# Four layers on one core: six gain pieces in the first attention, eight in the second, the last gain parked in DRAM, the row maxima in a PSUM place of their own, a merged opening, and one table set for exponential and logarithm

## The chip, the cores and the metric

The kernel runs on one core of one Trainium2 chip. The metric is the device time of one execution in microseconds (us), given as the median of three runs. Beside it stands one profiled execution, whose trace is what the rows below are read from.

## The reference, cut to what matters

`x` is 4 x 256 tokens of 256 features. Four layers follow each other, each of an attention part and a feed-forward part, and each part is preceded by a condition. The condition multiplies `silu`-like `x * sigmoid(x)` work by a factor, here called the gain. It is computed from a side input `k` (4 x 256 x 256), a per-channel decay and a bonus `u`, by one scan forward in time and one backward:

```python
decay = exp(-exp(w)) * (0.5 + 0.5 * tf)           # tf = sigmoid(sum(cond))
ek  = exp(min(k, 30));  ekv = ek * k
nf, df = forward scan of ekv, ek                   # a = a * decay + ekv_t
nb, db = the same scans backward in time
euk = exp(min(u + k, 30))
num = nf + nb - ekv + euk * k
den = df + db - ek + euk
gain = (num / max(den, 1e-8)) * (0.8 + 0.2 * tf)
```

There are eight conditions (two for each layer). None of their gains depends on `x`, so all of them can be computed at any time before they are used. Layer 0 is a causal attention of 16 heads of 16 with ternary weights, then a gated low-rank sum; layer 1 a windowed attention of 16 heads of 128, then 64 routed experts; layer 2 an attention over the batch, then 64 routed experts; layer 3 an attention of 16 heads of 16 with low-rank weights, then a ternary feed-forward part.

## The kernel before, in words

The features are on the partitions (`xT`, `hT`: 128 x 2 x 1024), the gains lie in `m.gain` with room for `CONDS` = 4 conditions, condition `i` in place `i % 4`. A gain is made by the class `Gains` in two **pieces**, one for each half of the features, so there are sixteen pieces. A piece is a list of `STEPS` = 15 steps on VectorE (`Gains.vector`) and ScalarE (`Gains.scalar`). On VectorE it has eight scans forward (L222), eight backward (L248), five operations of 1024 columns (L231, L234, L254, L259, L261) and four of 256 (L239). On ScalarE it has eight scalings of a scan's state (L288), an exponential (L293), and the reciprocal of the denominator as `Relu`, `Ln`, `Exp` (L276, L279, L282). The reciprocal of a piece is taken while the next piece's forward scans run; the operations of step 4 and later wait for it (`seed`).

Pieces run alone or **hosted**. `Gains.alone` has a block of its own. In a hosted stage (`beside`) the attention hands out the steps evenly over its slots: slot `s` takes the steps from `s * steps // SLOTS` to `(s + 1) * steps // SLOTS`, behind the slot's own work on each engine.

The order of the program is written out by hand, as blocks that all engines enter and leave together, and waits on semaphores inside them:

1. `load_constants`: 14 loads on SyncE's queue, waited for. Then the weights of layer 0 are started.
2. `gains.prepare(True, 0)`: the side input `kT` is loaded, `ek`, `ekv` and the decays are made, and SyncE fills the two DRAM buffers of the routed experts with zeros (28 transfers of 512 KB) and waits for them. Then pieces 0 and 1 run alone.
3. Layer 0: `attention_small_heads` hosts pieces 2 to 5 in 36 slots, layer 1: `attention_wide_heads` hosts pieces 6 to 13 in 70 slots.
4. After layer 1's experts a second `Gains` loads `kT` again, prepares again, and runs pieces 14 and 15 alone. Then comes layer 2.
5. Layer 3's attention is `attention_small_heads` again, hosting nothing.

`attention_small_heads` works on pairs of heads, one pair a slot. TensorE makes the scores twice: straight (L634), from which VectorE takes the row maxima (L748 in layer 0, L750 in layer 3) five slots ahead (`LEAD`), and turned (L642), with the maxima subtracted through an extra row of `q`, from which ScalarE takes the exponentials (L712). Everything else passes through one PSUM bank, `spare`, as **jobs** in a fixed order, one at a time, since each job waits for the reader of the one before it:

```python
if n >= 1:
    wait_read(pe, jobs[n - 1][2:])
bank = spare
```

The jobs are the projections k, q (L593) and v (L589), the turning of the four maxima of a group of heads (`rows`: TensorE L578, read by ScalarE L671, placed into `q` by a transfer L562) and the turning back of the result (`back`: L582, read by VectorE L733, L734). In layer 0 VectorE reads k and q (L681) and ScalarE v (L677), in layer 3 ScalarE reads k and q (L684) and VectorE v (L676).

In `attention_wide_heads` a slot is one head of one batch element: VectorE takes the maxima (L1115) and the bias (L1117), ScalarE the exponential (L1046), VectorE the reciprocal of its sum (L1121), ScalarE the scaling (L1060), TensorE turns it (L1004). VectorE also rotates the projections (L1104, L1106). Behind it come the hosted steps.

## Time and profile before

| | |
|---|---|
| median of 3 runs | 1712.79 us (1710.78 to 1727.09) |
| the profiled execution | 1704.38 us, its span 1703.1 us |
| mean granted TensorE clock | 0.835 |
| busy share of the span | TensorE 62%, VectorE 58%, ScalarE 36%, GpSimd 21% |
| operations of tables on ScalarE (ACT_TABLE_LOAD) | 1.283 us each, in all stages |
| opening up to the first operation of layer 0 | 99.85 us |
| layer 0's attention | 131 to 302 us |
| layer 1's attention | 398 to 835 us |
| second preparation and pieces 14, 15 | 1005 to 1064 us |
| layer 3's attention | 1475 to 1608 us |

Times in the trace count from the start of the span, which is the profiled execution's time but for 1.3 us. No engine bounds the whole; each stage has a chain of its own, and the stages follow each other without overlap, so that what one of them loses or gains moves all behind it.

### The profile page before, as it was taken

How to read it: one execution, taken by the hardware profiler on the slowest of the kernel's cores; microseconds unless marked ns; L12 is line 12 of the kernel's file. 1: busy time of each engine (PE TensorE's matmuls, PEld its weight loads, DVE VectorE, ACT ScalarE, POOL GpSimd, SP SyncE). 2: the span in 40 equal slices, each digit the busy share in tenths (PEclk: the TensorE clock that was granted, in tenths of full speed). 3: DMA queues.
4: the chain of work that ended last, by engine and by line, in shares of the span. 5: the costliest groups of instructions: out<-in, count | busy, mean ns of one | idle time of the engine just before them, and what ended most of it. 6: DMA issues, size and time to landing. Idle time of an engine off the chain costs nothing. (4 is left out here: it accounts for less than half of the span.)

```text
span 1703.1 us, 17508 instructions
## 1 busy us (share of the span) xinstructions
PE 1061.4 (62%) x5548; PEld 675.4 (40%) x5548; DVE 981.6 (58%) x1992; ACT 619.4 (36%) x1376; POOL 350.0 (21%) x288
## 2 busy tenths in 40 slices
PE   0027665388888888887486730515166785788865
PEld 0013433333455454554245530203055574555433
DVE  1654777425888898787373247574944432244256
ACT  1322557101566555657323414101022220144343
POOL 0000000002222222220006700340067771000022
PEclk9996889579999999999688975757579987799787
DMA  8300000300000100000237740006067775100000
GB/s 338 127 0 2 2 3 1 124 0 7 25 13 13 38 1 13 1 1 1 70 136 258 277 182 0 1 0 229 12 178 226 233 224 179 50 2 3 1 1 25
DMA packets 46493, 127.50 MB, mean 75 GB/s; under 512 B 8387, under 2 KB 14235, under 8 KB 44195
## 3 DMA queue, kind: packets, MB, share of 16 engines
q1 hardware_dynamic: 35651, 94.91, 16.2%
q0 software_dynamic: 10752, 31.47, 5.6%
q8 instruction: 46, 0.75, 0.2%
q14 instruction: 44, 0.36, 0.1%
HBM read 94.77 MB, written 31.85 MB: 74 GB/s over the span
## 5 line engine op out<-in xcount | busy, mean ns | idle before, releaser
L1253 POOL DMA_INDIRECT l_moe_got<-routed_rows,l_moe_get x96 | 99.4, 1036 | 248.3 <-DVE l_moe_get L1514 219.5
L1079 POOL TENSOR_TENSOR l_attn_k<-tok 128x512 f32<-128x512 f32 x32 | 51.6, 1613 | 368.5 <-DVE tok L1106 368.5
L1319 PE MATMUL l_moe_banks<-l_moe_xsT,l_moe_wt 128*88 128x128 f32 (+1 forms) x768 | 111.1, 293 | 0.0
L1528 DVE CAST l_moe_put<-l_moe_got 64x1 uint32<-64x1 f32 (+1 forms) x128 | 19.3, 151 | 155.9 <-ACT l_moe_half L1422 98.6
L1262 POOL DMA_INDIRECT routed_out<-l_moe_y,l_moe_put x96 | 95.8, 998 | 41.2 <-issue 23.2
L1319 PEld LDWEIGHTS l_moe_banks<-l_moe_xsT,l_moe_wt 128*88 128x88 f32 (+1 forms) x768 | 100.8, 184 | 0.5 <-issue 0.4
L1415 ACT ACTIVATE l_moe_xsT<-l_moe_banks 128x256 f32<-128x256 f32 x96 | 36.7, 383 | 176.5 <-PE l_moe_banks L1308 175.8
L1046 ACT ACTIVATE l_attn_probs<-l_attn_banks,l_attn_bias 128x128 f32<-128x128 f32 (+1 forms) x128 | 52.6, 417 | 116.7 <-DVE l_attn_bias L1117 116.6
L248 DVE TENSOR_TENSOR_SCAN gains_f<-gains_dec,gains_f 128x256 f32<-128x256 f32 x128 | 89.2, 756 | 0.3
L1106 DVE TENSOR_TENSOR tok<-l_attn_banks,l_attn_sin 64x512 f32<-64x512 f32 x128 | 88.1, 688 | 1.7
L1308 PE MATMUL l_moe_banks<-ident,l_moe_got 128*128 128x128 f32 x192 | 44.2, 315 | 68.2 <-DMA l_moe_got<-routed_rows,l_moe_get 67.8
L750 DVE TENSOR_REDUCE l_attn_top<-l_attn_banks 128x2 f32<-128x512 f32 x64 | 41.3, 687 | 75.9 <-PE l_attn_banks L634 75.5
L1079 POOL TENSOR_TENSOR l_attn_q<-tok 128x512 f32<-128x512 f32 x32 | 46.0, 1437 | 173.8 <-DVE tok L1106 173.8
L634 PE MATMUL l_attn_banks<-l_attn_k,l_attn_q 16*128 16x256 f32 (+1 forms) x512 | 76.0, 420 | 5.0 <-DVE l_attn_top L750 3.9
L1004 PE MATMUL l_attn_banks<-ident,l_attn_probs 128*128 128x128 f32 x192 | 37.2, 308 | 62.7 <-ACT l_attn_probs L1060 62.6
L288 ACT ACTIVATE gains_f<-gains_f,gains_rest 128x255 f32<-128x255 f32 x128 | 56.1, 503 | 46.0 <-DVE gains_f L222 46.0
L642 PE MATMUL l_attn_banks<-l_attn_q,l_attn_k 32*128 32x256 f32 (+1 forms) x512 | 72.0, 402 | 0.7 <-ACT l_attn_probsT L712 0.7
L984 PE MATMUL l_attn_banks<-hT,l1a_w_k 128*128 128x512 f32 x128 | 66.1, 644 | 6.1 <-PEq L315 6.1
L319 ACT ACT_TABLE_LOAD x8 | 10.3, 1283 | 161.2 <-PEq L1228 47.5
L222 DVE TENSOR_TENSOR_SCAN gains_f<-gains_dec,gains_ekv 128x256 f32<-128x256 f32 x64 | 50.1, 835 | 31.5 <-remote 30.8
L1328 PE MATMUL l_moe_banks<-l_moe_wt,l_moe_inner 128*64 128x256 f32 (+1 forms) x256 | 64.8, 416 | 1.2 <-DVE l_moe_inner L1532 1.2
L1004 PEld LDWEIGHTS l_attn_banks<-ident,l_attn_probs 128*128 128x128 f32 x192 | 24.0, 152 | 103.9 <-ACT l_attn_probs L1060 91.4
(334 smaller groups left out, 2703.5 us busy)
## 6 DMA issues: line engine op xcount, KB each, us to landing
l_moe_wt<-in_l_w_e SPq DMA_DIRECT2D x64, 304.0 KB, 3.6
l_moe_wt<-in_l_w_e SPq DMA_DIRECT2D x32, 512.0 KB, 5.2
routed_out<-gains_first_zeros SPq DMA_DIRECT2D x28, 512.0 KB, 14.1
l_moe_wt<-routed_out SPq DMA_DIRECT2D x8, 1024.0 KB, 4.8
l_moe_wt<-routed_out SPq DMA_DIRECT2D x8, 768.0 KB, 6.0
gains_kT<-in_fsideT SPq DMA_DIRECT2D x2, 1024.0 KB, 6.4
l1a_w_q<-in_l_w_q SPq DMA_DIRECT2D x4, 512.0 KB, 5.3
l1a_w_k<-in_l_w_k SPq DMA_DIRECT2D x4, 512.0 KB, 6.9
```

The lines of the kernel that those rows point to most:

```text
L248: last = dve.tensor_tensor_scan(state, decay, state, 0.0, ALU.mult, ALU.add)
L288: last = act.activation(state, state, ACT.Copy, scale=self.rest[:, i, ct, b:b + 1])
L634: last = pe.matmul(straight[:, i % 3, cols], q[of, b % 2, g, nt * P:(nt + 1) * P], k[of, b % 2, g, 0:cols.stop - cols.start], start=not ca ...
L642: last = pe.matmul(turned[:, i % 3, cols], k[of, b % 2, g, nt * P:(nt + 1) * P], q[of, b % 2, g, queries], start=not causal, stop=not caus ...
L984: last = pe.matmul(into, w[:, g % 2, ct, n * P:(n + 1) * P], m.hT[:, ct, t], start=ct == 0, stop=ct == CT - 1)
L1004: last = pe.transpose(turned[:, n * P:(n + 1) * P], probs[:, i % 2, n * P:(n + 1) * P], m.ident[:, :])
L1079: pool.tensor_tensor(qk["qk".index(kind)][:, u % 2, h, :], straight[:, n % 2, :], crossed[:, n % 2, :], ALU.add).then_inc(s_pos, 1)
L1106: last = dve.tensor_tensor(pair(crossed[dst, r % 2, :]), pair(x[src, :]), sin[src, :].unsqueeze(1).broadcast_to([64, 2, T]), ALU.mult)
L1253: pool.indirect_dma_start(got[:, u % RING, :], None, routed.rows, bass.IndirectOffsetOnAxis(ap=get[:, u:u + 1], axis=0)).then_inc(gathered ...
L1262: pool.indirect_dma_start(routed.out, bass.IndirectOffsetOnAxis(ap=put[:, u:u + 1], axis=0), y[:, u % STORES, :], None).then_inc(scattered ...
L1319: last = pe.matmul(banks[0:rows_i, 2 + u % 2, n * P:(n + 1) * P], wt[:, u % ring, at:at + rows_i], xsT[:, u % 2, ct, :], start=ct == 0, st ...
L1328: last = pe.matmul(banks[of, 6 + u % 2, 0:C], of_inner[0:n_down, u % 2, of], wt[0:n_down, u % ring, w_in + e * C:w_in + (e + 1) * C], star ...
```

## The change

- `load_constants` is gone. A stage `Arrivals` issues all opening loads in the block of `prepare`: first the four that the preparation needs (`kT`, `ones`, `wu`, `condT`), then the other eleven and the weights of layer 0, then the zero fills. The engines wait for the first four (`early`) only. The others are waited for in a block after the first pieces (`arrive`), the fills in a block after layer 0 (`clear`).
- Pieces 0 and 1 run in the block of `prepare`, right behind the preparation (`alone` is gone).
- Layer 0's attention hosts six pieces (2 to 7), layer 1's the last eight (8 to 15).
- The last condition's gain (pieces 14, 15) stays in the scratch tile `zv`; SyncE writes it to DRAM (`last_gain`) from inside layer 1's attention, and waits for it there. It is loaded into place 0 of `m.gain` in a block after layer 2's first condition, and waited for in a block after layer 2's experts. The second `Gains` is gone.
- ScalarE loads the table set `natural_log_exp_and_others` by hand ahead of pieces and in both hosting attentions. `Exp` of the reciprocal moves from step 2 to step 3, the scalings from steps 1 to 4 to steps 2, 4, 5, 6.
- In `attention_small_heads` (both layers) the maxima are no longer a job: they are turned into the free half of the bank of `weighed`, behind the scores of each odd step (`turn_maxima`), guarded by semaphores of their own. The `back` jobs of the first three batch elements move from steps 10 and 11 to steps 11 and 15 of their batch element.

```diff
+EXP_AND_LN = "natural_log_exp_and_others"
...
+        self.first = [(side, "fsideT"), (m.ones, "ones"), (m.wu, "wu"), (m.condT, "condT")]
+        self.rest = [(m.xT, "xT"), (m.ident, "ident"), (m.ident_b, "ident_b"), (m.mask_causal, "mask_causal"),
...
+    def issue(self, sp, weights):
+        for tile, name in self.first:
+            sp.dma_start(tile[:], self.d[name]).then_inc(self.early, 16)
+        for tile, name in self.rest:
+            sp.dma_start(tile[:], self.d[name]).then_inc(self.late, 16)
+        for (tile, source), loaded in zip(weights.pairs, weights.loaded):
+            sp.dma_start(tile, source).then_inc(loaded, 16)
+        sp.wait_ge(self.zeroed, 1)
+        n = self.m.routed_1.clear(sp, self.zeros, self.d["null_1"], self.filled)
+        n += self.m.routed_2.clear(sp, self.zeros, self.d["null_2"], self.filled)
...
+    def spill(self, sp):
+
+        for ct in range(CT):
+            sp.wait_ge(self.s_gain, self.SPILL + ct - self.counted + 1)
+            sp.dma_start(self.m.last_gain[:, ct, :], self.zv[:, :]).then_inc(self.spilled, 16)
+        sp.wait_ge(self.spilled, 16 * CT)
...
                     act.activation(ek[:, :, :], ek[:, :, :], ACT.Exp).then_inc(ek_ready, 1)
+                    act.preload_act_table_set(EXP_AND_LN)
+                    for step in range(self.steps()):
+                        self.scalar(act, step)
...
+                    into = self.zv[:, t] if q >= self.SPILL else self.m.gain[:, i % CONDS, ct, t]
...
+            if p > self.SPILL:
+                dve.wait_ge(self.spilled, 16 * (p - self.SPILL))
...
-        if k < 3 and n:
+        if k in (0, 1, 3) and n:
...
-        if 1 <= k < 5 and inside:
+        if k in (2, 4, 5, 6) and inside:
...
-            jobs += [(first + 2 * PAIRS + 2 + nt, 1, "back", b, nt) for nt in range(2)]
-        jobs += [(2 * g - 3, 1, "rows", g // GROUPS, g % GROUPS) for g in range(groups)]
+            jobs += [(first + 2 * PAIRS + 2 + (nt if b == B - 1 else 1 + 4 * nt), 1, "back", b, nt) for nt in range(2)]
...
+                def turn_maxima(g):
+
+                    pe.wait_ge(s_top, HG * (g + 1))
+                    if g >= 3:
+                        pe.wait_ge(s_kept, g - 2)
+                    if g:
+                        pe.wait_ge(s_maxima_read, g)
+                    for nt in range(2):
+                        last = pe.transpose(maxima[:, nt * P:(nt + 1) * P], top[:, g % 2, nt, :], m.ident[:, :])
+                    last.then_inc(s_maxima, 1)
...
+                    pe.wait_ge(s_maxima_read, min(g + 3, groups))
...
+                    if step % 2 and 0 <= (step + 3) // 2 < groups:
+                        turn_maxima((step + 3) // 2)
                     do_jobs(step, 1)
...
+                        act.activation(rows[:, g % 2, :], maxima, ACT.Copy).then_inc(s_maxima_read, 1)
...
+                beside.spill(sp)
...
-                gains.prepare(True, 0)
-                gains.host(2).alone()
-                w.arrive()
+                gains.prepare(0, 2, arrivals, w)
+                arrivals.arrive(w)
                 layer0(nc, m, d, w, gains)
+                arrivals.clear()
...
-            with Gains(nc, m, d, "gains4") as gains:
-                gains.prepare(False, 14)
-                gains.host(2).alone()
...
-                              beside=gains.host(4))
+                              beside=gains.host(6))
...
+                sp.dma_start(m.gain[:, 0], m.last_gain).then_inc(back, 16)
```

What stands on VectorE in layer 0's attention, around its slots 0 to 4 (maxima, then the readers of k and q, then the hosted steps). Before:

```order
68 L748 TENSOR_REDUCE l_attn_top<-l_attn_banks 128x1 x12
69 L222 SCALAR_TENSOR_TENSOR gains_f<-gains_dec,gains_ekv 128x256 x2
70 L748 TENSOR_REDUCE l_attn_top<-l_attn_banks 128x1 x4
71 L681 TENSOR_TENSOR l_attn_k<-l_attn_banks,inv_row 128x512
72 L222 SCALAR_TENSOR_TENSOR gains_f<-gains_dec,gains_ekv 128x256 x2
73 L222 SCALAR_TENSOR_TENSOR gains_f<-gains_dec,gains_ek 128x256 x2
74 L748 TENSOR_REDUCE l_attn_top<-l_attn_banks 128x1 x4
75 L681 TENSOR_TENSOR l_attn_q<-l_attn_banks,inv_row 128x512
76 L222 SCALAR_TENSOR_TENSOR gains_f<-gains_dec,gains_ek 128x256 x2
77 L748 TENSOR_REDUCE l_attn_top<-l_attn_banks 128x1 x8
```

And now:

```order
66 L803 TENSOR_REDUCE l_attn_top<-l_attn_banks 128x1 x12
67 L277 SCALAR_TENSOR_TENSOR gains_f<-gains_dec,gains_ekv 128x256 x4
68 L803 TENSOR_REDUCE l_attn_top<-l_attn_banks 128x1 x4
69 L732 TENSOR_TENSOR l_attn_k<-l_attn_banks,inv_row 128x512
70 L277 SCALAR_TENSOR_TENSOR gains_f<-gains_dec,gains_ek 128x256 x4
71 L803 TENSOR_REDUCE l_attn_top<-l_attn_banks 128x1 x4
72 L732 TENSOR_TENSOR l_attn_q<-l_attn_banks,inv_row 128x512
73 L803 TENSOR_REDUCE l_attn_top<-l_attn_banks 128x1 x4
74 L304 SCALAR_TENSOR_TENSOR gains_f<-gains_dec,gains_f 128x256 x4
```

Between one slot's maxima and the next stand two or three steps now, where one or two stood: 98 steps are handed out over the 36 slots instead of 68.

What stands on TensorE in the same attention at a slot that has a group's maxima to turn, with the semaphores it waits for. Before:

```order
315 L634 MATMUL l_attn_banks<-l_attn_k,l_attn_q 128x128 x2
316 L642 MATMUL l_attn_banks<-l_attn_q,l_attn_k 128x256 x2
317 L634 MATMUL l_attn_banks<-l_attn_k,l_attn_q 128x256 x2
318 L642 MATMUL l_attn_banks<-l_attn_q,l_attn_k 128x128 x2
319 L578 MATMUL l_attn_banks<-ident,l_attn_top 4x128 [waits l0_attn_top,l0_attn_job_read_by_dve]
320 L578 MATMUL l_attn_banks<-ident,l_attn_top 4x128
321 L589 MATMUL l_attn_banks<-l0a_t_v,l0a_xq 128x256 [waits l0_attn_job_read_by_act]
```

And now:

```order
313 L684 MATMUL l_attn_banks<-l_attn_k,l_attn_q 128x128 x2
314 L692 MATMUL l_attn_banks<-l_attn_q,l_attn_k 128x256 x2
315 L684 MATMUL l_attn_banks<-l_attn_k,l_attn_q 128x256 x2
316 L692 MATMUL l_attn_banks<-l_attn_q,l_attn_k 128x128 x2
317 L643 MATMUL l_attn_banks<-ident,l_attn_top 4x128 [waits l0_attn_maxima_read,l0_attn_kept,l0_attn_top]
318 L643 MATMUL l_attn_banks<-ident,l_attn_top 4x128
319 L628 MATMUL l_attn_banks<-l0a_t_v,l0a_xq 128x256 [waits l0_attn_job_read_by_dve]
```

The place is the same; the turning of the maxima no longer waits for VectorE to have read this slot's job, and the job behind it no longer waits for ScalarE to have read the maxima.

What stands on ScalarE in layer 1's attention where the first hosted piece has its logarithm. Before:

```order
224 L1067 ACTIVATE l_attn_q<-l_attn_banks 128x256
225 L279 ACT_TABLE_LOAD
226 L279 ACTIVATE gains_seed<-gains_seed,gains_eps 128x1024
227 L288 ACTIVATE gains_f<-gains_f,gains_rest 128x255 x2
228 L282 ACT_TABLE_LOAD
229 L282 ACTIVATE gains_seed<-gains_seed 128x1024
230 L288 ACTIVATE gains_f<-gains_f,gains_rest 128x255 x2
231 L1046 ACTIVATE l_attn_probs,l_attn_total<-l_attn_banks,l_attn_bias 128x128
```

And now:

```order
226 L1125 ACTIVATE l_attn_q<-l_attn_banks 128x256
227 L337 ACTIVATE gains_seed<-gains_seed,gains_eps 128x1024
228 L347 ACTIVATE gains_f<-gains_f,gains_rest 128x255 x2
229 L1104 ACTIVATE l_attn_probs,l_attn_total<-l_attn_banks,l_attn_bias 128x128
230 L1104 ACTIVATE l_attn_probs,l_attn_total<-l_attn_banks,l_attn_bias 128x256
```

Both table loads are gone and the exponential has moved behind the next slot's work. In the whole program 54 table loads stood, and 20 stand now: 16 of the 17 in this attention, 8 of the 9 in layer 0's, a net 3 of the 7 in the opening and all 7 of the second preparation and its pieces are gone.

## Rows read from the trace of the kernel before

**Rows 1.** The page, part 1: busy us (share of the span) xinstructions.

```profile
PE 1061.4 (62%) x5548; PEld 675.4 (40%) x5548; DVE 981.6 (58%) x1992; ACT 619.4 (36%) x1376; POOL 350.0 (21%) x288
```

**Rows 2.** Timeline, opening: start, us, engine line op [idle before <-releaser].

```profile
20.22 1.23 DVE L179 TENSOR_SCALAR gains_ek<-gains_kT 128x2048 f32<-128x2048 f32 x1 [7.76 <-DMA gains_kT<-in_fsideT]
...
21.48 1.91 ACT L171 ACTIVATE gains_ek<-gains_ek 128x2048 f32<-128x2048 f32 x1 [4.64 <-DVE gains_ek L179]
...
23.50 2.29 DVE L191 TENSOR_TENSOR gains_ekv<-gains_ek,gains_kT 128x2048 f32<-128x2048 f32 x1 [0.72 <-ACT gains_ek L171]
56.55 2.44 DVE L222 TENSOR_TENSOR_SCAN gains_f<-gains_dec,gains_ekv 128x256 f32<-128x256 f32 x4 [30.76 <-remote]
...
76.39 1.22 DVE L231 SCALAR_TENSOR_TENSOR gains_z<-gains_z,gains_seed 128x1024 f32<-128x1024 f32 x1 [2.23 <-ACT gains_seed L282]
...
94.88 1.23 DVE L231 SCALAR_TENSOR_TENSOR gains_z<-gains_z,gains_seed 128x1024 f32<-128x1024 f32 x1 [6.11 <-ACT gains_seed L282]
...
99.85 2.29 DVE L427 TENSOR_REDUCE l_ternary_part<-l_w_qk 128x1 f32<-128x2048 f32 x1 [0.77 <-PEq L479]
```

**Rows 3.** DMA issues by line: count, KB each, median us to landing.

```profile
routed_out<-gains_first_zeros SPq DMA_DIRECT2D x28, 512.0 KB, 14.1
...
xT<-in_xT SPq DMA_DIRECT2D x1, 1024.0 KB, 4.8
...
routed_rows<-l_moe_gate SPq DMA_DIRECT2D x2, 512.0 KB, 3.4
```

**Rows 4.** Windows: stretch, length, busy us (x) of each engine, PEclk, DMA, GB/s.

```profile
0.00:56.00 56.00, 0.56 (x2) 0.50 (x2) 4.83 (x12) 6.37 (x7) 1.15 (x5) 1.00 0.92 353
...
56.50:99.10 42.60, 0.00 (x0) 0.00 (x0) 33.97 (x50) 20.83 (x28) 0.00 (x0) 1.00 0.00 0
...
159.00:302.00 143.00, 91.77 (x952) 53.64 (x948) 109.38 (x236) 84.51 (x156) 0.00 (x0) 0.86 0.01 2
398.00:835.00 437.00, 365.94 (x1280) 212.43 (x1280) 357.83 (x664) 244.55 (x657) 97.60 (x64) 0.93 0.03 11
...
1475.00:1608.00 133.00, 111.50 (x976) 69.08 (x976) 48.81 (x88) 57.52 (x127) 0.00 (x0) 0.91 0.01 2
```

**Rows 5.** Waits, 131 to 302 us: waiter <- releaser: total us, times, longest.

```profile
DVE l_attn_top L748 <- PE l_attn_banks L634: 40.9, 22, 5.1
...
PE l_attn_banks L578 <- DVE l_attn_q L681: 7.4, 4, 1.9
PE l_attn_banks L578 <- DVE l_attn_k L681: 7.3, 3, 2.7
...
PE l_attn_banks L593 <- ACT l_attn_rows L671: 6.1, 6, 1.7
```

**Rows 6.** Waits of VectorE, 398 to 835 us.

```profile
DVE l_attn_rtot L1121 <- ACT l_attn_probs L1046: 50.3, 35, 5.7
```

**Rows 7.** Timeline around one logarithm and one exponential of a hosted piece.

```profile
691.86 1.28 ACT L279 ACT_TABLE_LOAD   x1
...
699.09 0.17 DVE L1121 RECIPROCAL l_attn_rtot<-l_attn_total 128x2 f32<-128x2 f32 x1 [5.73 <-ACT l_attn_probs L1046]
```

**Rows 8.** Timeline, from layer 1's experts to layer 2.

```profile
1005.42 1.28 ACT L165 ACT_TABLE_LOAD   x1 [24.77 <-PEq L1228]
...
1008.07 0.33 SPq L148 DMA_DIRECT2D gains_kT<-in_fsideT  x1
...
1059.99 1.67 DVE L239 SCALAR_TENSOR_TENSOR gain<-gains_zv,gains_minus,gains_z 128x256 f32<-128x256 f32 x4
1063.71 1.28 ACT L319 ACT_TABLE_LOAD   x1 [6.34 <-PEq L479]
```

**Rows 9.** Waits of TensorE, 1470 to 1610 us (layer 3's attention).

```profile
PE l_attn_banks L593 <- ACT l_attn_rows L671: 5.6, 6, 1.2
PE l_attn_banks L589 <- ACT l_attn_rows L671: 3.9, 4, 1.2
...
PE l_attn_banks L578 <- DVE tok L734: 3.6, 3, 1.4
```

146 lines of the change are left out of this document (82 added, 64 removed).

## The prediction

> **What bounds the kernel now.** I read the page first. Its first part [rows 1] shows TensorE busy for 62% of the span and VectorE for 58%, so no engine bounds the whole. The stages do not overlap, so what counts is which wait ends last in each stage that the change touches. I went through the timeline of the opening, then through a table of windows with one row a stage, then through the lists of waits inside the three attentions, and last through the timeline between layer 1's experts and layer 2.
>
> The opening takes 99.85 us until layer 0's first operation [rows 2]. VectorE has `ekv` at 25.8 and its first scan starts at 56.55, after 30.76 us of idle time put down to "remote": these are the 28 zero fills, the queue moving 353 GB/s in that stretch [rows 4]. Pieces 0 and 1 take 42.5 us alone, of which VectorE is busy 34.0 [rows 4]; the rest are waits for ScalarE's seed, 2.23 and 6.11 us of them in two places [rows 2]. Each seed is `Ln` and `Exp` with a table load of 1.28 us ahead of each (one such load is in [rows 7]).
>
> In layer 0's attention (159 to 302 us are its 36 hosting slots) VectorE is busy 109.4 of 143 us and TensorE 91.8 [rows 4]. They wait for each other: VectorE 40.9 us for straight scores, TensorE in short pieces for the one PSUM bank that all jobs share [rows 5].
>
> In layer 1's attention VectorE is busy 358 and TensorE 366 of 437 us [rows 4]. VectorE has one notable wait, for ScalarE's exponential: 50.3 us in 35 waits [rows 6]. Some 0.98 of each is the plain way there and back. The long ones, up to 5.73 us, come right behind a table load and a logarithm [rows 7].
>
> Between layers 1 and 2 the second preparation and pieces 14 and 15 stand alone from 1005.4 to 1063.7 us [rows 8].
>
> **The opening: about -46 us.** `kT` is now the first transfer at about 0.7 us. The first transfer of the queue before, 1 MB as well, took 4.8 us [rows 3], and the three small ones behind it are issued about 0.5 us apart, so I put their arrival at 6.0. From there ScalarE sets the pace: two small exponentials (0.5 together), a table load, the sigmoid (0.2), a table load and `ek` of 1.91, which is 5.2 us. Of these only `ek` stood behind `kT`'s arrival before. Then comes `ekv` of 2.29 [rows 2], so that with the ways between engines the first scan starts at about 13.7 instead of 56.55: -42.9. The two pieces follow in the same block. With both table loads gone the seed of piece 0 is made within the 4.8 us of the next forward scans (1.15 + 1.15 + 0.9 + 1.06), so the 2.23 us wait goes; of the 6.11 us wait 2 x 1.28 goes. That is -4.8. The semaphores of the merged block are cleared before the next one: +0.8 or so. Sum: -46.9, rounded to -46. The fills stay behind the work: the queue moves the same 19.8 MB in the first 56 us [rows 4], which end at 57 as before, while layer 0's first operation stands at about 53 and waits for the transfers ahead of the fills only. The block of `prepare` does wait for the last fill to be issued; since a fill lands 14.1 us after its issue [rows 3], that is at about 43, ten us under cover. If that cover were gone (no queue depth) the end would be at 57, +4. Range of the term: -40 to -48. The added block `clear` behind layer 0: +0.7.
>
> **Layer 0's attention: about +12 us.** Two pieces more are two times 17.0 us of VectorE (33.97 for two [rows 4]): 109.4 + 34.0 = 143.4 us of work where 143 us passed. VectorE becomes the bound. A slot is then 1.15 us of maxima, 0.68 of a job in most, and 2.72 hosted steps of about 1.2 instead of 1.89, 4.4 us in all, against the 2.5 us that TensorE is busy per slot (91.8 in 36) and some 3.3 us from one slot's first maximum to the next slot's scores. So the 40.9 us wait mostly fills with hosted work. What idle time stays: about 3.4 us at the tail (the last seed has no cover: relu, log and exponential, against 4.4 before), a few us in the first slots, before TensorE and VectorE are in step, and some tenths in slots with two steps and no job. I take 13 us: 156.5 instead of 143, +13.5. The edit of the maxima helps here too: 7.4 + 7.3 us of TensorE's waits at L578, and 6.1 behind L671, are of the job chain [rows 5]. But TensorE is no longer what VectorE waits for, so in the 36 slots I count that relief as already in the 13 us. Ahead of them, in the eight slots that host nothing, it is worth one link: -1.5. ScalarE gets 2 x 8.4 us of work and loses 8 table loads (10.3 us), a small sum that has room. Range: idle of 4 us (+3) to 27 us, most of what there is now (+25).
>
> **Layer 1's attention: about -18 us, and +3.5 for the spill.** The number of pieces is the same; 16 table loads and the bunching of four steps leave ScalarE. I added VectorE's waits at L1121 in the two or three slots at and behind each of the first seven logarithms: 31 us. The longest pair of them, 5.73 [rows 7] and its like at 753 us (5.72), is two loads, the log, the exponential and two scalings in one slot; in the new order only the log and one scaling are left there, and the wait should fall to about 1.2. In the four pieces whose waits are split (1.5 and 1.8) I expect about 2.2 each, for the other two 1.7 and 2.8. Sum 4 x 2.2 + 2 x 4.5 + 1.7 + 2.8 = 22. TensorE is busy 366 of 437 us, so now and then it will be late where VectorE is early; I take 18. Lower bound of the gain: only the loads themselves where they stand in a wait, 14. Upper: 27, all but the floor. The last slot's seed is covered by the output products as before. The spill: SyncE writes 512 KB behind the last operation of VectorE and the block waits for it. A transfer of this size took 3.4 us [rows 3]: +3.5. The first half of the spill has 12 us of slots until `zv` is written again.
>
> Here the Trainium skill ("ScalarE: Activation LUTs", section "Table sets: the hidden batching unit") says that log and exponential share a set, so that a run of both needs one load, and its example counts 2.7 us for a load. The trace has 1.28 us for each. By the page's figure the removed loads in this stage would be worth 43 us instead of 20.5; the measured one stands.
>
> **Between layers 1 and 2: -54.6 us.** Everything from 1005.4 to the table load of layer 2's condition at 1063.71 [rows 8] goes, but for two empty blocks (1 us) and for SyncE: until 1008.07 [rows 8] it is clearing semaphores, which the preparation did not wait for and the empty blocks do. So the condition starts at 1009.1. Bounds: -53 and -57. New blocks: the load of `last_gain` ahead of the projection (+0.5, its 4.8 us of transfer lie under the projection and attention of layer 2), and the wait behind layer 2's experts (+0.4).
>
> **Layer 3's attention: about -10 us.** TensorE is busy 111.5 of 133 us [rows 4] and hosts nothing. Its waits for the reader of the maxima are 5.6 + 3.9 us and for the reader of `back` 3.6 [rows 9], 13.1 together, and each is a place where it would have gone on. Some of it comes back as waits for the maxima of the slot before, since only three straight places exist. I take 10; bounds 4 and 14.
>
> **Sum.** -46 + 0.7 + 12 - 18 + 3.5 - 54.6 + 0.9 - 10 = -111.5. The profiled execution would go from 1704.4 to 1592.9 us. It lies 8.4 us under the median of 1712.8, so for the median I forecast **1601 us**.
>
> **Rivals.**
>
> *The first attention does not absorb its two pieces.* The hosted steps come in lumps, ScalarE's too, and TensorE stands idle longer between them. TensorE's granted clock is 0.86 in these slots [rows 4]. If the sparser stream brings it to half (the 1.2 GHz level), 91.8 us of products become 91.8 x 0.86 / 0.5 = 158, and with the 22 us of waits that do not shrink the slots take 180 instead of 156.5: 1625. For it: VectorE's longer slots. Against it: TensorE stood idle for 51 of the 143 us before, and had 0.86 all the same [rows 4]. The Trainium skill ("TensorE: Matmul & The Clock Gate", "Part 1") has the array fall back to 1.2 GHz when it idles, which is this rival's way. Chance 0.17.
>
> *TensorE still paces the first attention, and is now faster.* If the job chain was what made the slots long, and hosted work fills VectorE's idle time nearly whole, the stage grows by 3, and the second one gains all of 27: 1583. For it: 40.9 us of waits at L748. Against: 143.4 us of work leave no room for less than 143. Chance 0.14.
>
> *The change does not do what it says.* The hand-placed set is lost at an automatic load, so that log and exponential keep switching. That gives back 18 in the wide attention and 5 in the opening: 1624. The instruction order speaks against it, with 20 loads instead of 54. Chance 0.03.
>
> *Slower than before.* One mechanism could do it: in layer 1's attention TensorE's clock of 0.93 falls to the lower level. 366 us of products at 0.93 become 681 at 0.5, so the stage grows by 315 - 71 = 244 us and the kernel ends at 1863. It decides from a mean clock of about 0.62 there: 366 x 0.93 / 0.62 is 549, which is 112 us over 437. Against it: the change takes waits out of this stage, and the clock there was 0.93 with TensorE idle for 71 us [rows 4]. Chance 0.02.
>
> **How the numbers follow.** My forecast has 0.64. Its own spread from the bounds of the terms is about 12 us to either side. The range should leave out 2 in 10: it takes in the second rival's 1583 and reaches to the first one's 1625: 1580 to 1626. All cases but the last are faster by over 1%, which is about what a measurement of this kernel can tell from no change. So 0.97 faster, 0.01 within 1% and 0.02 slower.
>
> **What would show it.** The first scan at about 14 us and the ternary sums at 53. No idle "remote" there. The hosting slots of layer 0 take about 156 us with VectorE busy over 90% of them, and its wait at the straight maxima falls under 12. In layer 1's attention no wait at the reciprocal over 3 us, and the stage 14 us shorter with the spill. The condition of layer 2 follows within 4 us of the experts. In layer 3's attention the waits behind the reader of the maxima are gone, 123 us. The prediction is wrong if layer 0's attention grows by more than 25 us, or if the waits in layer 1's attention come back as waits of VectorE for TensorE.

## The result and the profile after

The changed kernel takes **1576.89 us** (median, 1572.53 to 1590.67) against 1713.62 us (1710.78 to 1727.09) on the same chip: a ratio of 0.9202, with a 95% interval of 0.9127 to 0.9277. The forecast was 1601 with a range of 1580 to 1626. The direction was right, the size was too small, and the time fell 3 us below the range. The profiled execution took 1572.53 us (span 1571.2) where the working had 1592.9.

The page's part 1 after, against [rows 1]:

```profile
PE 1045.5 (67%) x5542; PEld 665.0 (42%) x5546; DVE 975.2 (62%) x1980; ACT 568.1 (36%) x1337; POOL 350.4 (22%) x288
```

The work of the engines hardly changes, only ScalarE has 51 us less, 45 of which are table loads (54 before, 19 after). So the 132 us that the span lost come from waits and from work that stood alone, and have to be looked for by stage. The stages are cut at the sigmoids of the eight conditions; the first one is the opening with layer 0's ternary weights.

```
stage, from one sigmoid to the next (us)   before    after  difference  forecast
start to layer 0's condition               113.04    66.11    -46.9      -46
layer 0's attention, output, clear         215.46   225.06     +9.6      +12.7
layer 0's mixture                           65.75    65.86     +0.1        0
layer 1's attention with the spill         448.68   434.54    -14.1      -14.5
layer 1's experts, the gap behind them     222.08   166.40    -55.7      -54.6
layer 2's attention                         99.12   100.11     +1.0      +0.5
layer 2's experts                          298.43   298.38     -0.1      +0.4
layer 3's attention                        162.39   138.41    -24.0      -10
the rest                                    78.15    76.33     -1.8        0
```

Layer 3's attention makes 14 of the 20 us that the working missed. The rest is small: 3.1 in layer 0, 0.9 in the opening, 1.1 in the gap (a table load of 1.28 us that was not counted), and 1.8 behind layer 3's attention, where the change does nothing and a second execution of the changed kernel had 78.3 us again.

The opening after, against [rows 2], in the timeline:

```profile
9.61 1.91 ACT L222 ACTIVATE gains_ek<-gains_ek 128x2048 f32<-128x2048 f32 x1
...
13.95 1.27 DVE L277 TENSOR_TENSOR_SCAN gains_f<-gains_dec,gains_ekv 128x256 f32<-128x256 f32 x2
...
47.38 1.22 DVE L286 SCALAR_TENSOR_TENSOR gains_z<-gains_z,gains_seed 128x1024 f32<-128x1024 f32 x1 [3.55 <-ACT gains_seed L340]
...
52.90 2.29 DVE L473 TENSOR_REDUCE l_ternary_part<-l_w_qk 128x1 f32<-128x2048 f32 x1 [1.33 <-PEq L131]
```

The first scan is at 13.95 (13.7 was forecast), the ternary sums at 52.90 (53), and the wait for the last seed is 6.11 - 2 x 1.28 = 3.55, as worked out. In the windows that answer to [rows 4], with the engines in the order TensorE, its weight loads, VectorE, ScalarE, GpSimd (the opening, layer 0's slots with the last hosted steps, layer 1's attention, layer 3's attention from its first maximum to the last product):

```profile
0.00:52.90 52.90, 0.59 (x2) 0.50 (x2) 38.88 (x63) 23.23 (x32) 1.15 (x5) 1.00 0.96 374
109.60:264.00 154.40, 103.65 (x946) 59.99 (x944) 142.04 (x286) 88.22 (x172) 0.00 (x0) 0.75 0.01 2
357.00:790.00 433.00, 358.91 (x1280) 208.63 (x1280) 360.11 (x666) 224.88 (x644) 97.30 (x64) 0.94 0.05 16
1370.90:1480.60 109.70, 100.68 (x968) 65.60 (x968) 48.63 (x88) 56.53 (x125) 0.00 (x0) 0.97 0.01 3
```

The queue is 0.96 busy while the pieces run: the fills now lie beside work. Layer 0's slots take 154 us (156.5 was forecast, 143 before), and VectorE is busy 92% of them. TensorE's granted clock there is 0.75, where it had 0.86. The waits that answer to [rows 5] and [rows 6], of layer 0's and of layer 1's attention:

```profile
DVE l_attn_top L803 <- PE l_attn_banks L684: 20.6, 12, 3.4
...
DVE l_attn_rtot L1179 <- ACT l_attn_probs L1104: 30.6, 33, 1.9
```

VectorE's wait for straight scores in layer 0 halved, from 40.9 us to 20.6, but did not fall under the 12 that the prediction named. In layer 1 the wait behind a logarithm is at most 1.9 us now (5.73 in [rows 7]), and the sum of these waits fell by 19.7, where 22 were worked out. What the spill costs stands in the timeline at that stage's end. The last product on VectorE ends at 778.07, and the next issue of SyncE comes 5.2 us later:

```profile
776.40 1.67 DVE L295 SCALAR_TENSOR_TENSOR gains_zv<-gains_zv,gains_minus,gains_z 128x256 f32<-128x256 f32 x4
778.11 0.32 SPq L173 DMA_DIRECT2D last_gain<-gains_zv  x1
783.27 0.34 SPq L522 DMA_DIRECT2D l2f_w_g<-in_l_w_g  x1
```

In a version without the spill (below) the same distance is 2.45 us (750.72 to 753.17), so the spill costs 2.7 there, not 3.5. The stage as a whole was no shorter without it (435.4 us against 434.5), so those 2.7 us are seen in the timeline alone. Between layers 1 and 2, where [rows 8] had two pieces, the experts' last sum ends at about 955 and the condition follows:

```profile
952.74 1.28 DVE L1641 TENSOR_TENSOR xT<-xT,l_moe_banks 128x512 f32<-128x512 f32 x2 [0.50 <-PE l_moe_banks L1444]
957.97 2.00 ACT L365 ACTIVATE l_cond_sig<-xT 128x1024 f32<-128x1024 f32 x2 [28.53 <-PEq L525]
```

No table load stands ahead of this sigmoid, and none was foreseen to go: 1.3 us more than forecast.

**Layer 3's attention.** One turn of the maxima before, in the timeline (L578 the turn, L750 the maxima of the next pair, L712 the exponentials, L671 ScalarE's copy of the turned maxima, L593 the next projection):

```profile
1527.63 0.38 PE L578 MATMUL l_attn_banks<-ident,l_attn_top 128*4 128x128 f32 x2
1527.73 1.29 DVE L750 TENSOR_REDUCE l_attn_top<-l_attn_banks 128x2 f32<-128x512 f32 x2 [2.72 <-PE l_attn_banks L634]
1527.79 1.09 ACT L712 ACTIVATE l_attn_probsT<-l_attn_banks 128x512 f32<-128x512 f32 x2 [0.29 <-PE l_attn_banks L642]
1528.76 0.36 ACT L671 ACTIVATE l_attn_rows<-l_attn_banks 4x256 f32<-4x256 f32 x1
...
1529.17 1.99 PE L593 MATMUL l_attn_banks<-hT,l3a_w_qk 128*128 128x256 f32 x8 [1.16 <-ACT l_attn_rows L671]
...
1532.27 1.29 DVE L750 TENSOR_REDUCE l_attn_top<-l_attn_banks 128x2 f32<-128x512 f32 x2 [3.25 <-PE l_attn_banks L634]
```

and the same turn after (L643, L805, L632, L775):

```profile
1413.74 0.38 PE L643 MATMUL l_attn_banks<-ident,l_attn_top 128*4 128x128 f32 x2
1413.84 1.29 DVE L805 TENSOR_REDUCE l_attn_top<-l_attn_banks 128x2 f32<-128x512 f32 x2 [2.72 <-PE l_attn_banks L684]
...
1413.96 1.89 PE L632 MATMUL l_attn_banks<-hT,l3a_w_qk 128*128 128x256 f32 x8
1414.87 0.36 ACT L775 ACTIVATE l_attn_rows<-l_attn_banks 4x256 f32<-4x256 f32 x1
...
1416.96 1.29 DVE L805 TENSOR_REDUCE l_attn_top<-l_attn_banks 128x2 f32<-128x512 f32 x2 [1.83 <-PE l_attn_banks L684]
```

Before, the projection needs the bank that the turned maxima are in, so it stands behind ScalarE's copy, and the copy stands behind two exponentials. After, it follows the turn at once. The distance from one pair of maxima to the next is 4.54 us before and 3.12 after, 1.4 us at this place. A whole batch element of eight slots, with the same products in it, before and after:

```profile
1544.85:1574.79 29.94, 25.04 (x249) 15.87 (x248) 12.24 (x23) 14.24 (x32) 0.00 (x0) 1.00 0.01 2
```

```profile
1428.11:1453.76 25.65, 24.09 (x249) 15.98 (x248) 12.14 (x22) 14.11 (x32) 0.00 (x0) 1.00 0.01 3
```

It is 4.29 us shorter at the same clock of 1.00, though TensorE's idle time in it shrank by only 3.34 (4.90 to 1.56). The other 0.95 us stood in its busy time.

### The profile page after: what moved, and what is told of

It reads as the page before. It is cut to its first block and busy times, and to the rows that moved or that the text cites. A ratio compares the mean times of both kernels' runs of the same rounds, so it can differ in the third digit from the quotient of the medians.

```text
span 1571.2 us, 17417 instructions
## 1 busy us (share of the span) xinstructions
PE 1045.5 (67%) x5542; PEld 665.0 (42%) x5546; DVE 975.2 (62%) x1980; ACT 568.1 (36%) x1337; POOL 350.4 (22%) x288
## 5 line engine op out<-in xcount | busy, mean ns | idle before, releaser
L805 DVE TENSOR_REDUCE l_attn_top<-l_attn_banks 128x2 f32<-128x512 f32 x64 | 41.3, 687 | 60.3 <-PE l_attn_banks L684 59.9
L692 PE MATMUL l_attn_banks<-l_attn_q,l_attn_k 32*128 32x256 f32 (+1 forms) x512 | 78.0, 430 | 0.7 <-ACT l_attn_probsT L761 0.7
L1366 PEld LDWEIGHTS l_moe_banks<-ident,l_moe_got 128*128 128x128 f32 x192 | 23.0, 153 | 102.1 <-DMA l_moe_got<-routed_rows,l_moe_get 97.2
L1035 PE MATMUL l_attn_banks<-l1a_w_v,hT 128*128 128x512 f32 x128 | 61.4, 602 | 0.0
## 6 DMA issues: line engine op xcount, KB each, us to landing
routed_out<-arrivals_zeros SPq DMA_DIRECT2D x28, 512.0 KB, 14.8
```

The lines of the kernel that those rows point to most:

```text
L692: last = pe.matmul(turned[:, i % 3, cols], k[of, b % 2, g, nt * P:(nt + 1) * P], q[of, b % 2, g, queries], start=not causal, stop=not caus ...
L1035: last = pe.matmul(into, m.hT[:, ct, u % 2 * HALF + n * P:u % 2 * HALF + (n + 1) * P], w_v[:, g % 2, ct, :], start=ct == 0, stop=ct == CT - 1)
L1366: last = pe.transpose(banks[:, 4 + u % 2, ct * P:(ct + 1) * P], got[:, u % RING, ct * P:(ct + 1) * P], m.ident[:, :])
```

## Experiments

Twelve runs; stages are cut as above. A stage whose code is the same in two kernels differed by up to 5 us in most places (layer 2's experts 297.3 to 302.0), and by more in the attentions of layers 0 and 3, which is a point of its own below. Stages are read from one execution each, medians from four.

**The maxima alone.** The kernel before with the attention function of the changed one, without its table set.

```diff
-        jobs += [(2 * g - 3, 1, "rows", g // GROUPS, g % GROUPS) for g in range(groups)]
+                    if step % 2 and 0 <= (step + 3) // 2 < groups:
+                        turn_maxima((step + 3) // 2)
```

> The kernel before with one part of the change alone: the maxima have a place and a semaphore of their own, and the two turns back are three slots further apart (both in the attentions of layer 0, still with four hosted pieces, and layer 3). Theory A (in layer 3 the products behind each turn of the maxima stood waiting for ScalarE's copy, some 1.4 us at each of about fifteen places, and the stage's end gains from TensorE's clock): layer 3's stage, from the sigmoid of its first condition to that of its second, falls from 162.4 to 138.4 us as in the full change, by 24. In layer 0 the same chain paced the slots, so that stage falls too, by 8 to 14, since VectorE has only 109 us of work in 143. All in all -32 to -38: about 1678 us. Rival B (layer 3's extra gain is something else than this edit, say the state of the clock in that one execution): layer 3's stage falls by 10 to 14 and the kernel ends near 1692.

Measured: 1676.93 us, ratio 0.9823 (0.9747 to 0.9899). Layer 3's stage took 141.6 us (-20.8), layer 0's 204.9 (-10.6). Theory A holds: this edit makes layer 3's gain, and it pays in layer 0 too, where the prediction gave it 1.5 us. Ahead of the turn at layer 3's end, where the kernel before had a granted clock of 0.52, this one had 1.00.

**The turns back as before.** The changed kernel with `(nt if b == B - 1 else 1 + 4 * nt)` again `nt`.

> The changed kernel with the two turns back of each batch element in neighbouring slots again, as in the kernel before; the maxima keep their own place. Theory A: the place of the maxima is what counts. A turn back that waits for VectorE's reading of the one ahead costs TensorE up to 1.4 us for each of three elements in each of two attentions: +1 to +5 us in all, layer 3's stage at 139 to 142. Rival C (the spreading of the turns back made most of layer 3's unexpected gain): layer 3's stage at 147 or more, the kernel +12 or more.

Measured: 1585.88 us, 9 above the changed kernel, ratio 0.9270 (0.9189 to 0.9351), so the intervals overlap. Layer 3's stage took 139.7 us (+1.3), layer 0's 230.4 (+5.3). Theory C falls. The rest of the profiled execution's 17 us stood in stages that this edit doesn't touch.

**Four and ten pieces.** `gains.host(6)` and `gains.host(8)` as `host(4)` and `host(10)`.

> The changed kernel with the pieces split as before between the two attentions that come first, but with all of them hosted: layer 0's hosts four (not six), layer 1's ten (not eight). Theory A: layer 0's stage loses what two pieces cost it. If VectorE bounds it with six pieces (134 of 144 us busy) and the chain of TensorE and VectorE with four, it falls by 20 to 26 us, from 225 to about 202. Layer 1's attention has some 65 us in which VectorE is idle and takes 34 us more of its work: if half of that fits into the idle time it grows by 17, if a slot grows by all of it by 34, plus room for ScalarE. Net -8 to +12 us, most likely +3. Rival: the wide attention absorbs nearly all (grows by under 10), and the kernel is 12 us or more faster than the changed one.

Measured: 1575.91 us, the same as the changed kernel. Layer 0's stage took 193.5 us (-31.5), layer 1's 461.9 (+27.4). VectorE's work for two pieces is 34.0 us [rows 4], so neither attention takes much of a hosted piece into its idle time: 15.8 us for a piece in the one, 13.7 in the other. TensorE's clock moved with it: 0.95 in the middle of layer 0's stage with four pieces, 0.78 with six. The rival falls, and the fall in layer 0 was beyond what theory A allowed.

**Own loads.** The three lines `act.preload_act_table_set(EXP_AND_LN)` are taken out.

> The changed kernel without the three hand-placed table sets, so that each function brings its own load; the new order of ScalarE's hosted steps stays. Theory A (the set is what took 32 loads of 1.28 us out, 2 behind each piece): opening +5, layer 0's attention +3 to +8, layer 1's attention +10 to +16; in all +18 to +29 us. Rival D (it was the spreading of ScalarE's steps over more slots that shortened the waits in layer 1's attention, and the loads lie beside other work): opening +5 and under +5 in each attention, in all under +13 us.

Measured: 1603.40 us, +26.5; 50 table loads instead of 19. The opening +4.8, layer 0's stage +12.0 (expected 3 to 8), layer 1's +9.4. Theory A holds in its sum. 31 loads of 1.28 us are 39.7 us of ScalarE, and the kernel grew by two thirds of that. In layer 0's stage the clock was lower too (0.72 in its middle part instead of 0.78), so its 12.0 us are not the loads' alone. The Trainium skill ("ScalarE: Activation LUTs", section "Table sets: the hidden batching unit") says that functions of one set share a load, which this run bears out: with the three lines there are 31 loads fewer.

**The maxima as before, all else changed.** The attention function of the kernel before, with the table set ahead of ScalarE's steps.

> The changed kernel with the maxima turned in the shared bank again and both turns back in neighbouring slots (the attention of layers 0 and 3 as in the kernel before, but with the one table set in layer 0 and six pieces hosted there). The maxima's edit alone gave 10.6 us in layer 0's stage with four pieces. Theory A (the prediction's): with six pieces VectorE sets the slots, so the edit is worth nothing there: layer 0's stage +0 to +4 (225 to 229 us), layer 3's at 162, the kernel about 1601. Theory E (a slot is a chain through both engines, and what each edit takes or adds is summed): layer 0's stage +8 to +12 (235 us), layer 3's at 162, the kernel about 1611.

Measured: 1610.35 us, ratio 0.9398 (0.9332 to 0.9465), +33.5. Layer 0's stage took 240.0 us (+15.0): theory E, and more than it expected. The stage's middle part (from 45 us behind its start to 40 us before its end) here and in the changed kernel:

```profile
111.20:266.21 155.01, 113.53 (x937) 63.39 (x935) 132.51 (x271) 86.04 (x169) 0.00 (x0) 0.70 0.01 2
```

```profile
111.11:251.17 140.06, 101.03 (x937) 58.54 (x934) 131.08 (x268) 83.82 (x167) 0.00 (x0) 0.78 0.01 2
```

TensorE's 937 products took 12.5 us more, at a clock of 0.70 instead of 0.78. How much of the 15 us is the waits in the shared bank, and how much the lower clock that came with them, no run separates.

Layer 3's stage took 153.2, not 162: the same code as before, at the same work, was 9.2 us faster than in the profiled execution of the kernel before. The windows of its last products ahead of the turn and of the turn with the output product say why. First the kernel before, then this one:

```profile
1596.76:1608.68 11.92, 8.26 (x53) 3.82 (x49) 1.36 (x4) 2.94 (x6) 0.00 (x0) 0.52 0.00 0
1608.68:1624.95 16.27, 13.00 (x32) 7.06 (x32) 4.38 (x6) 2.48 (x3) 0.00 (x0) 0.72 0.00 0
```

```profile
1505.09:1513.57 8.48, 4.82 (x52) 2.39 (x49) 1.36 (x4) 2.88 (x6) 0.00 (x0) 1.00 0.01 2
1513.57:1525.89 12.32, 9.04 (x32) 4.66 (x32) 4.39 (x6) 2.48 (x3) 0.00 (x0) 1.00 0.00 0
```

The granted clock was 0.52 and 0.72 in the one, 1.00 in the other: 3.4 + 4.0 us. The other 1.9 us stand between the first and the last maximum (110.9 against 109.0), at 0.94 and 0.95. So in these executions the 24.0 us are two things: 14.8 between two kernels that both had 1.00 ahead of the turn (153.2 to 138.4), and 9.2 that go with the clock. Whether the edit also keeps the clock up is open: the kernel with the maxima alone had 1.00 there as well.

**Fillers in layer 3.** Products that nobody reads, in the condition and in the last slots:

```diff
+                for n in range(fill):
+                    pe.matmul(warm[:, 0:3 * P], m.ident_b[:, :], m.mask_causal[:, :], start=True, stop=True)
```

> The changed kernel with TensorE kept at work in layer 3 by products that nobody reads: 14 (bf16, 128 x 384) while the condition is formed, where it stood idle for 9.7 us, and 4 ahead of each of the last eight slots. Theory F (TensorE's clock is a part of the 24 us of layer 3: 0.50 at the stage's start, 0.61 and 0.50 at its end before, 0.97 to 1.00 there after): the first products run at 0.9 or more instead of 0.50, the prologue is 2 to 4 us shorter, the end no longer than now: layer 3's stage at 133 to 137 instead of 138.4. Rival G (the clock follows something else, or the fillers only stand in the way): clock at the start still 0.50 and the stage at 139 to 144, longer by what the fillers take.

Measured: 1577.10 us, no change. Inside layer 3's stage (136.2 us) both theories show. Here is the stretch from the condition to the first maximum, of the changed kernel and of this one:

```profile
1356.46:1370.88 14.42, 8.70 (x25) 5.91 (x25) 2.36 (x2) 3.68 (x6) 2.01 (x2) 0.56 0.00 0
```

```profile
1362.24:1373.08 10.84, 7.95 (x36) 4.97 (x34) 2.36 (x2) 3.68 (x6) 2.01 (x2) 0.90 0.00 0
```

The clock of the stretch is 0.90 instead of 0.56, and it is 3.6 us shorter. Its first eight products, without the fillers and with them:

```profile
1360.23 3.75 PE L632 MATMUL l_attn_banks<-hT,l3a_w_qk 128*128 128x256 f32 x8 [9.73 <-PEq L361]
```

```profile
1366.00 1.97 PE L635 MATMUL l_attn_banks<-hT,l3a_w_qk 128*128 128x256 f32 x8 [0.95 <-PEq L362]
```

In the last slots, where the clock was 1.00 anyway, the fillers only stood in the way (+2.7). The turn and the output product behind them ran at 1.00 instead of 0.88 and were 1.3 us shorter. The Trainium skill ("TensorE: Matmul & The Clock Gate", section "Part 1: The HAM clock gate") says that the array falls to 1.2 GHz while it idles. The traces agree: the eight products take 3.75 us behind an idle stretch of 9.7 us, and 1.97 when it was filled.

**Old order of the hosted steps.** `k in (0, 1, 3)` and `(2, 4, 5, 6)` back to `k < 3` and `1 <= k < 5`, with the one set.

> The changed kernel with ScalarE's hosted steps in the order of the kernel before (logarithm, exponential and four scalings in steps 0 to 4, not spread over 0 to 6); the one table set stays. With own loads and the new order layer 1's stage was 9.4 us longer than in the changed kernel. Theory H (the other half of that stage's gain is the spreading): layer 1's stage +6 to +10, layer 0's +0 to +4, kernel +6 to +14. Rival I (the loads are all of it): under +2 in each, kernel within 4 us.

Measured: 1586.92 us, +10.0. Layer 1's stage +4.3 and layer 0's +3.0, the rest in stages not touched. The waits at the reciprocal in layer 1's attention were 50.3 us before [rows 6], 38.7 with the new order and own loads, 38.5 with the one set and the old order, and 30.6 with both. Order and set each take some 8 to 12 us of waits. Theory H holds by the waits; by the stage it is at half of what it expected, and the stage alone would not show it, since the same code had 434.5 to 437.8 us there in five executions and this run has 438.8.

**The last two pieces in layer 3's attention.** Nothing is spilled. SyncE brings `kT` back behind layer 2's condition, into a place of the factors; the preparation stands behind layer 3's first condition.

```diff
-                layer3(nc, m, d, w)
+                apply_condition(nc, m, "l3_cond", 2)
+                with Gains(nc, m, d, "gains4", m.gain) as gains:
+                    gains.prepare(14, 0, side=back)
+                    layer3(nc, m, d, w, gains)
...
+                          beside=gains.host(2))
```

> A version that may beat both: layer 0's attention hosts four pieces, layer 1's eight (6 to 13), and layer 3's attention the last two, prepared behind layer 3's first condition in places of the factors no longer read; no spill to DRAM. From the stages measured: layer 0's -31.5, layer 1's -3.5 (no spill), the preparation +8 to +10 (nothing beside it), and two pieces in layer 3's attention, where VectorE is busy 56 of 138 us: by the maxima's chain, +4 to +15 (theory J: idle time takes most of them), against +28 to +32 as in the other two attentions (theory K: each hosted step lengthens the chain, however idle VectorE is). Kernel by J -11 to -23 us against the changed one, by K 0 to +5.

Measured: 1562.11 us (1558.91 to 1572.34), ratio 0.9130 (0.9058 to 0.9202): every run lies below every run of the changed kernel. Layer 0's stage took 193.6 us and layer 3's 154.1, 15.6 more than in the changed kernel: 7.6 for the preparation, and 8.1 for two pieces, their last seed and a clock of 0.73 at the end. Theory J. The maxima's stretch in this attention, with 58.7 us of VectorE's work instead of 35.8, is 2.4 us longer (96.8 against 94.4). Its part behind the first 20 us:

```profile
1367.23:1444.65 77.42, 69.50 (x754) 45.14 (x746) 58.70 (x101) 52.99 (x117) 0.00 (x0) 1.00 0.01 3
```

In layer 0 the same two pieces cost 31.5. There VectorE is at its limit, here TensorE is (69.5 of 77.4 us).

**Both kernels again.**

> The kernel before, unchanged, for a second look at layer 3's stage. Its attention took 162.4 us there with TensorE's clock at 0.52 in the twelve us ahead of the turn, and the same code in the kernel with the maxima as before took 153.2 at 1.00. Theory L (the place of the clock's dips belongs to the program and its instants): 161 to 163 us again, with the dip at the same place. Theory M (it changes from one execution to the next): another value, 150 to 162.

> The changed kernel, unchanged, for a second look at the same stage: by theory L 138 to 139 us, by theory M somewhere between 134 and 146.

Measured: layer 3's stage 157.2 us in the kernel before (162.4 the first time) and 140.0 in the changed one (138.4), so the gain in this second pair is 17.3 us. The dip ahead of the turn came at the same place, 0.52:

```profile
1608.14:1620.03 11.89, 8.23 (x53) 3.80 (x49) 1.37 (x4) 2.94 (x6) 0.00 (x0) 0.52 0.00 0
```

In the kernel before, only the beginning differed (107.7 us from first to last maximum instead of 110.9). Neither theory is right alone: the dip at the end stays, the one at the beginning moves. Layer 0's stage took 228.0 us in this execution, against 215.5 in the first, at a clock of 0.77 instead of 0.86 in its middle part:

```profile
158.32:301.29 142.97, 102.65 (x940) 58.42 (x938) 104.24 (x226) 78.91 (x151) 0.00 (x0) 0.77 0.01 2
```

**The opening alone.**

> The opening's edit alone (kT first, pieces 0 and 1 in the block of the preparation, fills and weights behind, one table set undone, so own loads); four and eight pieces hosted, maxima as before, the second preparation back between layers 1 and 2 (its two pieces in the block of the preparation too). Layer 0's first condition at 71 us instead of 113, as in the kernel with its own loads: -42; the fills' end +0.7; between layers 1 and 2 -1 to -3; the other stages as before: about 1669 us. Layer 3's attention is the code of the kernel before at another instant: by theory L and M alike anything from 150 to 163 us, and a value near 153 says that the extra 9 us of the kernel before are the clock's.

Measured: 1683.49 us, ratio 0.9804 (0.9761 to 0.9847), 14 above the forecast of 1669. The opening is at 70.9 as expected. Layer 0's stage took 234.4 us and layer 3's 167.1, with code that had 215.5 and 162.4: both at a lower clock (0.72 in layer 0's middle part, 0.59 in the first 20 us of layer 3's maxima).

**Fillers on top of the three hosts.** 12 to 14 such products in each of six conditions and 24 in the last preparation.

> The version that hosts the last two pieces in layer 3's attention, and besides 12 to 14 products that nobody reads in TensorE's idle time of each condition from layer 0's second on, and 24 in the last preparation. In layer 3 such products brought the first ones from 0.56 to 0.90 of the clock and the first maximum 3.6 us forward, without moving the median. If the same holds at six more places, each worth 1 to 3 us where the next products run at 0.50 now: -4 to -12 us against 1562. If the clock gained is lost again later: within 3 us of 1562.

Measured: **1554.70 us** (1550.39 to 1556.17), ratio 0.9062 (0.9030 to 0.9093), the fastest of all; its interval lies below that of the changed kernel. Against 1562 it is 7.4 us less, in the middle of what was expected. The intervals of the two ratios overlap (0.9058 to 0.9202 for the other), though no run of the one reaches a run of the other, so the fillers' share is likely but not settled. By stages the gain has no one place: layer 1's attention, layer 2's experts and layer 3's attention are 1.8 to 3.4 us shorter, layer 2's attention and layer 1's experts 1.9 and 3.0 longer.

Layer 3's stage in these kernels, in four parts: from the sigmoid to the first maximum, from there to the last pair of maxima, from there to the turn (the results are turned for the output product), and the turn with the output product.

```
us, by kernel              to first  first to last  to the  turn and  stage
                           maximum   maximum        turn    output
before                      14.3      110.9          20.9    16.3     162.4
before, again               12.3      107.7          20.9    16.3     157.2
opening only                15.4      114.6          20.8    16.4     167.1
maxima as before            14.4      109.0          17.5    12.3     153.2
after                       14.4       94.4          15.9    13.6     138.4
after, again                15.4       95.0          15.9    13.7     140.0
maxima only                 14.3       97.5          15.9    13.9     141.6
fillers in layer 3          10.8       94.4          18.7    12.3     136.2
last two pieces there       22.0       96.8          19.1    16.1     154.1
the same, with fillers      20.2       96.8          21.2    14.0     152.3
```

With the old attention the four executions have 153 to 167 us, mean 160.0. With the new one, hosting nothing and without fillers, the six executions (four and ten, own loads, old order besides the three shown) have 135 to 142, mean 138.7. The edit is worth 21 us on average. About 16 of that stand where the clocks compared are nearly equal (14.5 between the first and the last maximum, 1.6 ahead of the turn: maxima as before against after). The dip to 0.52 or 0.53 ahead of the turn came in three of four with the old attention and in none of these six with the new one, where that part took 15.9 us each time. With hosted pieces and fillers the new attention had a dip there too (0.64 in the last twelve us, 21.2 us for the part). What makes it come or stay away was not tried.

## Why the prediction was wrong

**The step that failed is the term for layer 3's attention**, -10 with bounds of 4 and 14, where the first pair of executions has -24.0 and the second -17.3. The mechanism was right: the products behind each turn of the maxima stood waiting for ScalarE's copy [rows 9], and they no longer do. The size was wrong.
- The price of a wait. I summed TensorE's idle time, 13.1 us, took 10 of it, and called 14 the bound. Idle time did go by about 10: with the maxima as before it is 16.2 us between the first and the last maximum, and 5.9 in the changed kernel.

```profile
1387.14:1496.09 108.95, 92.74 (x850) 58.92 (x854) 45.17 (x79) 48.71 (x108) 0.00 (x0) 0.95 0.01 2
```

```profile
1370.88:1465.31 94.43, 88.58 (x850) 58.67 (x854) 44.96 (x79) 48.45 (x108) 0.00 (x0) 0.96 0.01 3
```

  But the stretch lost 14.5 us, since a wait costs more than the idle time of the products' row: 4.29 us of time went for 3.34 us of idle time in one batch element. The distance between two pairs of maxima, 4.54 us before and 3.12 after, gives 1.4 for each of the ten projections that stood behind a turn (6 + 4 in [rows 9]), 14 in all. The weight loads' waits for the same copy are longer than the products' too, 12.4 us against 9.5:

```profile
PEld l_attn_banks L593 <- ACT l_attn_rows L671: 7.3, 6, 1.5
...
PEld l_attn_banks L589 <- ACT l_attn_rows L671: 5.1, 4, 1.5
```

- What went and what stayed. I counted the 3.6 us of waits for the reader of `back` as gone, and took off some 3 us for waits that would come back as waits for the maxima. The waits for the maxima were 3.9 us before and 3.3 after, so none came back. But the waits for `back`'s reader mostly stayed; they stand ahead of the projections now:

```profile
PE l_attn_banks L632 <- DVE tok L789: 2.5, 2, 1.3
...
PE l_attn_banks L621 <- DVE tok L789: 0.8, 1, 0.8
```

  The two errors nearly cancel, which is luck: nearly all of the gain is the copy's.
- The clock. It was 0.61 and 0.50 at the end of this stage in the trace I had, and I gave the change no part in it. In the execution that had 1.00 there the same code is 9.2 us shorter.

**Layer 0's attention: right in its sum, +9.6 for +12.7, by a sum that was wrong.** The runs take it apart, each with the clock that it had: two pieces +31.5 (four and ten), the one set -12.0 (own loads), the maxima's place -10.6 with four pieces and -15.0 with six. I had the two pieces at +13.5, the maxima at -1.5 and the set at nothing. That these errors cancel is luck. "TensorE is no longer what VectorE waits for" was the wrong thought: VectorE is busy 142 of 154 us, yet with the shared bank back the stage takes 15 us more. And TensorE's clock did fall, as the first rival had it, from 0.95 with four pieces to 0.78 with six. The stage's middle part with four pieces and own place:

```profile
111.21:219.74 108.53, 79.54 (x922) 48.07 (x916) 98.54 (x220) 68.72 (x142) 0.00 (x0) 0.95 0.01 2
```

TensorE's 79.5 us become 101.0 with six for as many products. The rival had 180 us for the slots, with the lower level throughout; they took 154. How much of the 31.5 us is the clock and how much VectorE's 34 us was not separated. The kernel before had 215.5 us here in one execution and 228.0 in another, the changed one 225.1 and 223.5. By the second pair the stage did not grow but fell by 4.4, so the +9.6 itself is known no better than to some 12 us.

**Layer 1's attention: right.** -14.1 for -14.5. The waits fell by 19.7 (22 expected), the spill cost 2.7 (3.5). Table loads and bunching were both named as the cause, and both are: set and order each have about half of the waits.

**The opening, the gap, the small blocks: right**, to 0.9, 1.1 and 0.5 us. The gap gave more, since the sigmoid's table stayed loaded (1.3 us). The block `clear` was not measured by itself.

**The second rival**, 1583, is the nearest in time but not in kind: it had the first attention growing by 3 with TensorE pacing it, and the wide one gaining 27. The first attention's slots grew by 11 us in the profiled pair, and the wide one gained 14 where the rival, with the spill, had 23.5. The last step, 8.4 us from the profiled execution to the median, was 4.4 for the changed kernel: it carried another 4 us of the miss.

## What to carry to other kernels

The waits removed here cost the distance that they added between two repetitions of the loop, so read that distance rather than the sum of the products' idle time. Hosted work was cheap only beside another engine that was the bound: two pieces with 34 us of VectorE's work cost 31.5 us in an attention where VectorE is the busy one and about 8, besides a preparation of 7.6, where TensorE is. Before a stage's term is built from one trace, look at the granted clock in it; where it dips below 1.00 near the ends, as in layer 3's stage here, the same code may take several us more or less in another kernel or another execution.

## What was not expected of the hardware

The same attention code had TensorE at a mean clock of 0.86, 0.77 and 0.72 in layer 0's middle part in three executions (the kernel before twice, the opening alone), and the stage took 215.5, 228.0 and 234.4 us. In layer 3's middle part, where the products stand close together, it was 0.97 to 1.00 in all of them. The Trainium skill ("TensorE: Matmul & The Clock Gate", section "Part 1: The HAM clock gate") says that the number of slow products of one kernel changes from run to run. The traces agree: the clock of one stage differs between two executions of the same program, and the one with the lower clock was 12.5 us longer in it. And 14 products of no use, 4.1 us of an idle engine, brought the first maximum behind them forward by 3.6 us.
